# A recommender kernel: all gathers made to skip the last table row, and two of eight blocks' dot products moved from TensorE to VectorE

## The edit

Unit 0 is filled and skipped like the others, straight from the PSUM banks where the end rows are spread; the end rows are loaded first on two queues. For blocks 1 and 4 TensorE makes no dot products, and ScalarE no whole copy: VectorE multiplies the gathered rows with weight rows that three new broadcast loads bring, and sums along the row. The last sums go to Pool. Orders on ScalarE and TensorE change too.

```diff
+    BY_ROWS = (1, 4)
+    BY_COLS = [b for b in range(BLOCKS) if b not in BY_ROWS]
...
         @block.sync
-            sp.dma_start(ids[:, 0, :], user_ids...).then_inc(ids_landed[0], 16)
-            for table in (1, 0):
-                last = TABLES[table].shape[0] - 1
-                sp.dma_start(end_row[:, table, :], TABLES[table][last:last + 1, :]).then_inc(end_row_landed, 16)
+            last = TABLES[0].shape[0] - 1
+            sp.dma_start(end_row[:, 0, :], TABLES[0][last:last + 1, :]).then_inc(end_row_landed[0], 16)
+            sp.dma_start(ids[:, 1, :], item_ids...).then_inc(ids_landed[1], 16)
...
+            sp.dma_start(w_rows[:, 0, :], cw1.rearrange("(a n) -> a n", a=1).to_broadcast([P, D])).then_inc(w_rows_landed, 16)
+            sp.dma_start(w_rows[:, 1, :], cw2.rearrange("(a n) -> a n", a=1).to_broadcast([P, D])).then_inc(w_rows_landed, 16)
+            sp.dma_start(w_rows[:, 2, :], Wo[0:D, :].rearrange("(a n) o -> a (n o)", a=1).to_broadcast([P, D])).then_inc(w_rows_landed, 16)
...
         @block.gpsimd
-                    if k == 0:
-                        pool.indirect_dma_start(out=x[:, k, s, :], ..., in_offset=offset).then_inc(x_landed[k][s], 16)
-                    else:
-                        pool.wait_ge(filled, k)
-                        pool.indirect_dma_start(..., bounds_check=TABLES[table].shape[0] - 2, oob_is_err=False).then_inc(x_landed[k][s], 16)
+                    pool.wait_ge(filled, k + 2 if k else s + 1)
+                    pool.indirect_dma_start(..., bounds_check=TABLES[table].shape[0] - 2, oob_is_err=False).then_inc(x_landed[k][s], 16)
+            pool.wait_ge(parts_ready, len(BY_COLS))
+            pool.wait_ge(row_dots_ready, DOTS * S * len(BY_ROWS))
+            (both, plus1, cross2, cross, base: five dependent Pool operations, the last sums)
...
         @block.scalar
-            act.dma_start(ids[:, 1, :], item_ids...).then_inc(ids_landed[1], 16)
+            act.dma_start(ids[:, 0, :], user_ids...).then_inc(ids_landed[0], 16)
+            last = TABLES[1].shape[0] - 1
+            act.dma_start(end_row[:, 1, :], TABLES[1][last:last + 1, :]).then_inc(end_row_landed[1], 16)
             act.dma_start(w1[:, CH:C1, :], ...).then_inc(w1_landed[1], 16)
             act.dma_start(w2[:, :, :], ...).then_inc(w2_landed, 16)
             act.preload_act_table(ACT.Relu)
...
             act.wait_ge(end_spread, 1)
-            nc.scalar.activation(end_rows[:, :, :], endp[:, :], ACT.Copy).then_inc(end_kept, 1)
-            act.wait_ge(end_kept, 1)
-            fill(1)
+            for s in range(S):
+                nc.scalar.activation(x[:, 0, s, :], tp[0][:, 0:HALF], ACT.Copy).then_inc(filled, 1)
+            act.wait_ge(end_spread, 2)
+            nc.scalar.activation(x[:, 1, :, :], tp[1][:, 0:HALF] (broadcast to S), ACT.Copy).then_inc(filled, 1)
+            fill(2)
...
             for b in range(1, BLOCKS):
                 hi_of(2 * b)
                 if b < TOGETHER:
                     whole_of(2 * b)
+                    hi_of(2 * b + 1)
                     keep_dots(b - 1)
-                    fill(2 * b + 4)
                     keep_h2(b - 1)
-                    hi_of(2 * b + 1)
+                    fill(2 * b + 5)
...
             keep_dots(LAST)
+            keep_parts(LAST - 1)
             keep_h2(LAST)
+            keep_parts(LAST)
...
         @block.vector
+            def row_dots(b, i):
+                for s in range(S):
+                    for table in range(2):
+                        dve.wait_ge(x_landed[2 * b + table][s], 16)
+                    nc.vector.scalar_tensor_tensor(
+                        products[:, (BY_ROWS.index(b) * DOTS + i) * S + s, :].rearrange("p (a n) -> p a n", a=2),
+                        x[:, 2 * b:2 * b + 2, s, :], 1.0, w_rows[:, i, :].rearrange("p (a n) -> p a n", a=2), ALU.mult, ALU.mult,
+                        accum_out=parts[:, b, s, 0, i:i + 1]).then_inc(row_dots_ready, 1)
...
                     deep_scores(b - 2)
+                    if b == 2:
+                        dve.wait_ge(w_rows_landed, 16 * DOTS)
+                    row_dots(BY_ROWS[(b - 2) // DOTS], (b - 2) % DOTS)
                 keep_h1(b)
...
         @block.tensor
             def dot_products(b):
+                if b in BY_ROWS:
+                    return
...
             def dots_to_rows(b):
+                if b in BY_ROWS:
+                    return
...
-            keep_warm(3)
-            spread_end_rows()
-            keep_warm(5)
+            keep_warm(2)
+            for table in range(2):
+                spread_end_row(table)
+            keep_warm(4)
...
-                dot_products(b - 1)
                 if b >= 2:
                     dots_to_rows(b - 2)
                     layer3(b - 2)
+                dot_products(b - 1)
...
-            dots_to_rows(LAST - 1)
-            layer3(LAST - 1)
             layer2_part(LAST, 0)
             dot_products(LAST)
             layer2_part(LAST, 1)
+            dots_to_rows(LAST - 1)
             dots_to_rows(LAST)
+            layer3(LAST - 1)
             layer3(LAST)
```

More of the change, by code:

```diff
@@ L55, in recommender, with wholes_up_to, nth @@
     TOGETHER = 3
+    BY_ROWS = (1, 4)
+    BY_COLS = [b for b in range(BLOCKS) if b not in BY_ROWS]
+    def wholes_up_to(k):
+        return sum(1 for j in range(k + 1) if j // 2 in BY_COLS)
+    def nth(b):
+        return BY_COLS.index(b)
     with ExitStack() as ctx:
@@ L107, in recommender @@
         parts = sb("parts", [P, BLOCKS, S, 2, 4])
+        w_rows = sb("w_rows", [P, DOTS, D])
+        products = sb("products", [P, DOTS * S * len(BY_ROWS), D])
         both = sb("both", [P, TILES, 4])
+        plus1 = sb("plus1", [P, TILES, 2])
         cross2 = sb("cross2", [P, TILES])
@@ L118, in recommender @@
         foldp = h3_bank[:, 256:257]
-        endp = tp[1]
         ids_landed = [sem("user_ids_landed"), sem("item_ids_landed")]
-        end_row_landed, vec_landed = sem("end_row_landed"), sem("vec_landed")
+        end_row_landed = [sem("user_end_row_landed"), sem("item_end_row_landed")]
+        vec_landed = sem("vec_landed")
         w1_landed = [sem("w1_user_landed"), sem("w1_item_landed")]
@@ L127, in recommender @@
         ones_ready, end_spread, end_kept, filled = sem("ones_ready"), sem("end_spread"), sem("end_kept"), sem("filled")
-        vec_zeroed, zeroed = sem("vec_zeroed"), sem("zeroed")
+        vec_zeroed, zeroed, parts_zeroed = sem("vec_zeroed"), sem("zeroed"), sem("parts_zeroed")
+        w_rows_landed, row_dots_ready = sem("w_rows_landed"), sem("row_dots_ready")
         ident_zeroed, ident_ready = sem("ident_zeroed"), sem("ident_ready")
@@ L137, in recommender @@
         dots_done, dots_ready, dotsT_done, parts_ready = sem("dots_done"), sem("dots_ready"), sem("dotsT_done"), sem("parts_ready")
-        both_ready, cross2_ready, cross_ready = sem("both_ready"), sem("cross2_ready"), sem("cross_ready")
+        both_ready, plus1_ready, cross2_ready, cross_ready = sem("both_ready"), sem("plus1_ready"), sem("cross2_ready"), sem("cross_ready")
         base_ready, score_ready, stored = sem("base_ready"), sem("score_ready"), sem("stored")
@@ L144, in _ @@
         def _(sp):
-            sp.dma_start(ids[:, 0, :], user_ids.rearrange("(p t) -> p t", t=TILES)).then_inc(ids_landed[0], 16)
-            for table in (1, 0):
-                last = TABLES[table].shape[0] - 1
-                sp.dma_start(end_row[:, table, :], TABLES[table][last:last + 1, :]).then_inc(end_row_landed, 16)
+            last = TABLES[0].shape[0] - 1
+            sp.dma_start(end_row[:, 0, :], TABLES[0][last:last + 1, :]).then_inc(end_row_landed[0], 16)
+            sp.dma_start(ids[:, 1, :], item_ids.rearrange("(p t) -> p t", t=TILES)).then_inc(ids_landed[1], 16)
             sp.dma_start(w1[:, 0:CH, :], dW1[0:HALF, :].rearrange("(c p) n -> p c n", p=P)).then_inc(w1_landed[0], 16)
@@ L160, in _ @@
             sp.dma_start(bo_all[:, :], bo.rearrange("(a n) -> a n", a=1).to_broadcast([P, 1])).then_inc(bo_landed, 16)
-            sp.wait_ge(score_ready, 2)
+            sp.dma_start(w_rows[:, 0, :], cw1.rearrange("(a n) -> a n", a=1).to_broadcast([P, D])).then_inc(w_rows_landed, 16)
+            sp.dma_start(w_rows[:, 1, :], cw2.rearrange("(a n) -> a n", a=1).to_broadcast([P, D])).then_inc(w_rows_landed, 16)
+            sp.dma_start(w_rows[:, 2, :], Wo[0:D, :].rearrange("(a n) o -> a (n o)", a=1).to_broadcast([P, D])).then_inc(w_rows_landed, 16)
+            sp.wait_ge(score_ready, 1)
             sp.dma_start(scores.rearrange("(p t) -> p t", t=TILES), score[:, :]).then_inc(stored, 16)
@@ L176, in _ @@
                     t = (k // 2) * S + s
-                    offset = bass.IndirectOffsetOnAxis(ap=row_ids[:, table, t:t + 1], axis=0)
-                    if k == 0:
-                        pool.indirect_dma_start(out=x[:, k, s, :], out_offset=None, in_=TABLES[table],
-                                                in_offset=offset).then_inc(x_landed[k][s], 16)
```

(112 more changed lines are left out.)

## What the kernel has to compute

```python
def _L0_rec_ref(user, item, user_emb, item_emb, cw1, cw2, dW1, db1, dW2, db2, dW3, db3, Wo, bo):
    ue = user_emb[user]                      # 2048 rows of 256, from 62500
    ie = item_emb[item]                      # 2048 rows of 256, from 12500
    x0 = jnp.concatenate([ue, ie], axis=-1)  # 2048 x 512
    x1 = x0 * (x0 @ cw1)[:, None] + x0
    x2 = x0 * (x1 @ cw2)[:, None] + x1
    h = jax.nn.relu(x0 @ dW1 + db1)          # 512 -> 256
    h = jax.nn.relu(h @ dW2 + db2)           # 256 -> 128
    h = jax.nn.relu(h @ dW3 + db3)           # 128 -> 64
    out = jnp.concatenate([x2, h], axis=-1) @ Wo + bo
    return out.reshape(-1)
```

## Where the time went without the edit

| | before |
|---|---|
| median of 3 runs | 66.93 us (65.28 to 67.4) |
| the profiled execution: its own time, its span | 64.85 us, 63.1 us |
| TensorE matmuls (PE) busy | 55.5 us (88%) |
| VectorE (DVE) busy | 36.3 us (58%) |
| ScalarE (ACT) busy | 33.1 us (52%) |
| GpSimd (POOL) busy | 33.1 us (52%) |
| granted TensorE clock | 1.0 |

### One profiled run, no edit

The page is one execution under the profiler, slowest core; times in us unless marked ns, Lnnn a source line. Parts: engine busy times, 40 slices in busy tenths (PEclk is TensorE's granted clock), DMA queues, the critical chain, the costliest instruction groups (busy, mean ns, idle before and its releaser), DMA issues.

```text
span 63.1 us, 1388 instructions
## 1 busy us (share of the span) xinstructions
PE 55.5 (88%) x501; PEld 49.5 (79%) x501; DVE 36.3 (58%) x119; ACT 33.1 (52%) x67; POOL 33.1 (52%) x38
## 2 busy tenths in 40 slices
PE   0979935979998999999999999999999999999610
PEld 0865914978796879997998899799979988997500
DVE  2426411636932591499737946892696479368670
ACT  0614905748567737576972893589077238600400
POOL 4075088887788867888666858884866000000000
PEclk9999999999999999999999999999999999999999
DMA  0595220100011000000000000100000000000000
GB/s 0 107 322 115 58 81 8 28 17 13 7 24 22 10 9 9 11 21 10 20 12 12 15 12 4 23 22 19 10 15 9 11 0 10 0 0 0 0 0 5
DMA packets 3530, 1.69 MB, mean 27 GB/s; under 512 B 2282, under 2 KB 3374, under 8 KB 3523
## 3 DMA queue, kind: packets, MB, share of 16 engines
q0 software_dynamic: 1536, 0.77, 5.7%
q1 hardware_dynamic: 1298, 0.42, 2.6%
q10 hardware_dynamic: 688, 0.40, 2.4%
HBM read 5.01 MB, written 0.01 MB: 80 GB/s over the span
## 4 chain that ended last, share of the span: by engine, by line
PE 68%; DMA 11%; DVE 8%; ACT 5%; issue 3%; POOL 2%
PE h1p L411 13%; PE h1p L405 12%; PE h1p L406 11%; PE tp L389 10%; DMA x<-L_rec_user_emb,row_ids 8%; PE dot_bank L440 6%; PE h_bank L458 4%; PE h_bank L423 4%; PE row_bank L448 3%; ACT xT_hi L200 3%; PE h_bank L424 3%; PE h_bank L426 3%; DMA ids<-r_user 3%; POOL x L179 2%; DVE h_lo L306 2%
## 5 line engine op out<-in xcount | busy, mean ns | idle before, releaser
L183 POOL DMA_INDIRECT x<-L_rec_item_emb,row_ids x16 | 16.2, 1015 | 6.7 <-issue 4.3
L405 PE MATMUL h1p<-xT_hi,w_hi 128*128 128x256 f32 x64 | 17.1, 289 | 1.0 <-ACT xT_hi L200 1.0
L183 POOL DMA_INDIRECT x<-L_rec_user_emb,row_ids x14 | 14.1, 1004 | 5.8 <-issue 3.4
L406 PE MATMUL h1p<-xT_hi,w_lo 128*128 128x256 f32 x64 | 16.6, 282 | 0.0
L200 ACT ACTIVATE xT_hi<-tp 128x512 fp32r<-128x512 f32 x16 | 9.0, 597 | 12.8 <-PE tp L389 12.8
L274 DVE TENSOR_TENSOR xT_lo<-tp,xT_hi 128x512 fp32r<-128x512 f32 x16 | 10.6, 686 | 8.0 <-ACT xT_hi L200 7.8
L411 PE MATMUL h1p<-xT_lo,w_hi 128*128 128x256 f32 x64 | 13.3, 289 | 0.0
L303 DVE TENSOR_SCALAR h_hi<-h1p,neg_b 128x256 fp32r<-128x256 f32 x16 | 7.7, 482 | 9.5 <-PE h1p L411 9.5
L405 PEld LDWEIGHTS h1p<-xT_hi,w_hi 128*128 128x128 f32 x64 | 12.1, 189 | 1.4 <-issue 0.9
L406 PEld LDWEIGHTS h1p<-xT_hi,w_lo 128*128 128x128 f32 x64 | 12.1, 190 | 0.0
L204 ACT ACTIVATE xT<-tp 128x512 f32<-128x512 f32 x16 | 9.6, 600 | 4.8 <-DVE xT_lo L274 4.8
(11 more groups left out here) (51 smaller groups left out, 55.1 us busy)
## 6 DMA issues: line engine op xcount, KB each, us to landing
w<-L_rec_dW ACTq DMA_DIRECT2D x1, 256.0 KB, 2.9
w<-L_rec_dW SPq DMA_DIRECT2D x1, 256.0 KB, 3.5
x<-L_rec_user_emb,row_ids POOLq DMA_INDIRECT x16, 2.5
x<-L_rec_item_emb,row_ids POOLq DMA_INDIRECT x16, 2.5
w<-L_rec_dW ACTq DMA_DIRECT2D x1, 128.0 KB, 3.5
b_rows<-L_rec_db SPq DMA_DIRECT2D x1, 64.0 KB, 4.3
vec_rows<-L_rec_cw SPq DMA_DIRECT2D x2, 2.0 KB
w<-L_rec_dW SPq DMA_DIRECT2D x1, 32.0 KB, 2.1
```

The source lines that it names most:

```text
L183: pool.indirect_dma_start(out=x[:, k, s, :], out_offset=None, in_=TABLES[table], in_offset=offset, bounds_check=TABLES[table].shape[0] - 2 ...
L405: mm(out, w1_hi[:, wc, cols], xT_hi[:, k, c, :], start=(wc == 0), stop=False)
L406: mm(out, w1_lo[:, wc, cols], xT_hi[:, k, c, :], start=False, stop=False)
```

## Expected

TensorE was taken to bound the kernel between 22 and 57 us. The terms -1.66 + 0.2 - 0.5 + 1.1 + 0.3 made -0.6 us, so 66.93 would become 66.3 us, range 64.6 to 68.2.

## Timing with the edit

New time over old: 1.0373, so slower.

The changed kernel is slower. Its median is 67.84 us (4 runs, 67.45 to 68.55) against 66.77 us (4 runs, 65.28 to 67.4); the ratio is 1.0373, 95% interval [1.0271, 1.0475]. The ratio leaves out every run more than 1.5% above the fastest of its kernel, and of the kernel before that left the one at 65.28 us, so that 1.0373 rests on a single run there (the medians are 1.6% apart). In a second set of runs the ratio was 1.0327 [1.0267, 1.0388], medians 70.21 against 67.7 us; there all four runs of the changed kernel (69.46 to 70.63) lie above all thirteen of the kernel before (67.28 to 68.8), and it is this that makes the loss certain. The forecast was 66.3 us.

The account below looks back on a forecast made before the run.

Parts of the forecast that it names:

- moves about 0.95 later: Start: unit 0's second gather, waiting for a spread end row and ScalarE's fill, was to come about 0.95 us later.
- 0.15 more: Start: three new broadcast loads, 768 KB, running into the same stretch as unit 0's gathers, were to add 0.15 us.
- So +1.1: Start: total lengthening, from the later second gather of unit 0 and the three new loads, 1.1 us.
- 1.66 us off TensorE: Middle, blocks 1 and 4: dot products and their transpose leave TensorE, saving 1.66 us, all on the path.
- 0.2 given back by VectorE: Middle: VectorE becomes the limit in the two shorter blocks, costing 0.2 us.
- 0.5 from ScalarE's order: Middle: second unit's high part of block 1 no longer waits behind dots, fill and h2 on ScalarE, saving 0.5 us.
- layer 2 no longer behind layer 3: End: layer 2 of the last block no longer stands behind layer 3; no separate size given.
- +0.3 us for Pool's five steps: End: five dependent Pool steps replace VectorE's last sums; the end was put at 0.3 us longer.
- The way to slower that was named: Start and middle: loads delay unit 0's gathers 2 us more, TensorE starts slowly, VectorE cancels the gain; 68.6 us.

## Review

### Why the prediction was wrong

The prediction added up a start 1.1 us longer, a middle 1.96 us shorter and an end 0.3 us longer, for 66.3 us. The kernel took 67.84, ratio 1.0373 [1.0271, 1.0475].

**The main cause of the slower time is that three 256 KB weight-row loads, which the change puts into the first microseconds, hold up unit 0's two gathers, and TensorE can do nothing until these land.** The loads are issued at 5.5 to 6.4 us, the gathers at 5.34 and 6.87 (before: 3.30 and 4.71). With only the loads held back until unit 1 had landed, the ratio went from 1.0373 and 1.0327 (two sets of runs) to 0.9815 [0.9721, 0.9909], and with the last sums moved as well to 0.9808 on another chip: a step of near 5%. The changed kernel was not run beside these two, so in microseconds the step is only bounded: 66.49 us lie 1.35 below the first set's 67.84 and 3.7 below the second's 70.21. On the second set's own chip, the kernel with the loads late and the whole start put back as it was took 67.66 us, ratio 0.9855 [0.9794, 0.9916]. The traces say the same: in four with late loads the second gather landed at 11.6 to 11.7 us, in four with the loads early beside the changed kernel's other orders at 13.0, 13.3, 15.3 and 15.6.

Each half alone showed no cost in time: the three loads added to the kernel before gave 1.0008 [0.9904, 1.0111], and the late gathers without the loads are in the two kernels at 0.98 above. Gathering unit 0 early and whole beside the early loads gave 0.9952 [0.986, 1.0044], but there too the second gather landed late, at 13.3. So it is shown that the loads' place costs the time; whether the later issue of the gathers is needed for the harm is not.

The two windows of the stretch in question, first of the kernel before, then of the changed one (busy time of PE, weight loads, DVE, ACT and POOL, granted clock, DMA share, GB/s):

```profile
8.00:10.00 2.00, 0.68 (x5) 0.28 (x4) 0.12 (x1) 0.00 (x0) 1.70 (x2) 1.00 0.27 67
10.00:12.00 2.00, 1.67 (x13) 1.38 (x12) 0.99 (x2) 1.76 (x4) 1.39 (x3) 1.00 0.04 10
```

```profile
8.00:10.00 2.00, 0.00 (x0) 0.00 (x0) 0.00 (x0) 0.00 (x0) 1.52 (x2) 1.00 0.65 225
10.00:12.00 2.00, 0.00 (x0) 0.00 (x0) 0.00 (x0) 0.00 (x0) 1.48 (x2) 1.00 1.03 176
```

TensorE, VectorE and ScalarE do nothing for four microseconds while the DMA engines are busy, at a share of 0.65 and then 1.03, mostly with rows that VectorE first reads at 29.7 us. The Trainium skill, page "DMA: Bandwidth & Descriptors", section "Issuing engines are not separate DMA queues", says that transfers started by SyncE, ScalarE and GpSimd run interleaved on the same 16 DMA engines; the trace agrees, with a share of 1.03 from 10 to 12 us and the gathers landing at 11.9 and 13.0.

Step by step:

- *The start: "moves about 0.95 later", "0.15 more", "So +1.1".* The step that failed is the 0.15 us for the three loads. It was argued from nothing: the rows showed no load of that size beside a gather, and the time at which the loads were needed was not asked for. Measured, with the loads early the second gather landed at 13.0 us in the first set of runs and at 15.3 and 15.6 in the second (the last with more warming products), against 11.6 with the loads late: 1.4 and 3.7 to 4.0 us. The 0.95 came out near enough: with the loads late, unit 1's transposes began at 16.15 and 16.56, 0.6 to 1.0 after those of the kernel before in a usual execution (15.52), although the gathers' start moved by 2.0 to 2.2 us. The first fill ended at 4.35 as estimated, but the bounded gather began 1.0 us after it; the kernel before showed that too (unit 1's gather began at 7.75, 0.87 after its fill) and I did not use it.
- *The trace that the forecast was read from* started quicker than usual: the second gather landed at 9.72, TensorE's layer-1 products of block 0 came 0.12 us apart, and the execution took 64.85 us, while the base of the sum was the median, 66.93. A later trace of the same kernel, of 67.4 us, has 11.06 and 0.21. So of the 4.09 us by which unit 1's transposes come later in the first pair of traces, 2.57 are the quick start of that one execution, which the change did not take away; against that later trace, with the changed kernel beside it on one chip, they come 4.39 us later (19.91, in a run of 70.53 us). The pace of 0.21 us, half of 0.12, stood in ten of eleven traces, with the granted clock at 1.00 in the changed kernel's.
- *The middle: 1.66 us off TensorE, 0.2 given back by VectorE, 0.5 from ScalarE's order.* Right in kind, and too small: 2.65 us. The two stretches without dot products took 5.02 us in place of 6.01 and 5.74, together 1.71 less. Up to block 2 another 0.77 was saved, where the orders on ScalarE and TensorE changed; the two were not undone one at a time. VectorE gave nothing back: a pair of row products took 1.3 us as forecast and fitted into its idle time, and the chain of waits stayed on TensorE.
- *The end: layer 2 no longer behind layer 3, and +0.3 us for Pool's five steps.* The 0.28 us to the last score operation fit by luck. Pool's last step was over at 62.56, 0.2 us before that operation, and was not in the chain; what ended last was layer 3 of the last two blocks, which the new order puts behind the last dot products. Missed was 0.68 us behind it: Pool's closing drain, the instruction with which it ends, lasts 3.09 us after its last operation and outlasts the store. With the sums on VectorE it was hidden.
- *The way to slower that was named* (loads holding the gathers up by 2 us, TensorE slow after the wait, VectorE giving the middle's gain back, 68.6 us) is in its first part what happened; VectorE gave nothing back, and the slow pace is no mark of the change.

Not settled: why the program's first gathers take 4 to 7 us even without the three loads, where later ones take 2.5; why gathers issued at 3.5 and 5.0 and gathers issued at 5.4 and 6.8 both landed near 11.5; why the same loads left the gathers alone in the kernel before; and what the slow pace of TensorE costs by itself, since 18 warming products in place of 4 ahead of the wait did not remove it.

### What to carry to other kernels

Ask of every load that a change adds when it is first read, and issue it behind whatever the first matmul waits for: here three loads needed at 29.7 us, issued at 5.5, turned a gain of near 2% into a loss of 3 to 4%, by the ratios. Two parts of a change that each show no cost can cost much together, so undo them one at a time and both. Read more than one trace of the kernel before ahead of a sum in tenths of a microsecond: here one execution started 2.6 us quicker than the next. Before work goes to an engine that has long been idle at the end, look at what that engine must still do after its last operation.

### What the runs showed of the hardware

- Pool's closing drain took 3.09 us behind its arithmetic (seven traces) and 6.0 to 6.3 us behind its gathers (four traces); only the second was hidden.
- Unit 0's two gathers, the first of the program, took 3.9 to 9.5 us from issue to landing, those in the middle of the program about 2.5.
- 18 warming products in place of 4 ahead of the wait gained nothing: TensorE then idled from 11.3 to 15.0 us, the granted clock read 0.50 (1.2 GHz) from 17 us, and block 0's products stayed at 0.21 us.
- A bounded gather on Pool that had to wait for its fill began 0.8 to 1.0 us after the end of that fill, the first of the program (7.75 after 6.88) and later ones (17.07 after 16.28) alike; one whose fill was long done followed the gather ahead of it at 0.3 us.
